# A graph network on one core: VectorE's scans and strided sums and products of a chunk, each issued as four instructions

## The edit

Every scan over a chunk (128 partitions x 896 elements) becomes four scans of 224 elements, which is eight features each. The strided sums and products of a chunk (the sum in `spread_rows`, the product with the edge weights in the pushes, the product with the edge weights in the last round) become four instructions of seven of the 28 columns each. The four are issued with no wait between them, and `done` waits for the last. The other strided writes into `msg` stay whole.

```diff
--- before.py
+++ after.py
@@ -881,6 +881,21 @@
             def copy(o, i_):
                 return V.tensor_scalar(o, i_, 1.0, None, ALU.mult)
 
+            def scan_rows(out_, km_, msg_):
+
+                n = W // 4
+                for q in range(4):
+                    ins = V.tensor_tensor_scan(out_[:, q * n:(q + 1) * n], km_[:, q * n:(q + 1) * n],
+                                               msg_[:, q * n:(q + 1) * n], 0.0, ALU.mult, ALU.add)
+                done(ins)
+
+            def by_columns(step):
+
+                n = CC // 4
+                for q in range(4):
+                    ins = step(slice(q * n, (q + 1) * n))
+                done(ins)
+
             for s in range(2):
                 copy(idxst[s][:, :], dst_i[:, s * CC:(s + 1) * CC]).then_inc(idx_staged, 1)
             done(V.tensor_tensor(keep[:, :], dprev, dst_i[:, :], ALU.is_equal))
@@ -1059,11 +1074,11 @@
             def spread_rows(rows, keep_on, i, c, n):
 
                 rv = v3(rows, AROW)
-                done(V.tensor_tensor(msg_tf, rv[:, :, 0:F], rv[:, :, F:AROW], ALU.add))
+                by_columns(lambda t: V.tensor_tensor(msg_tf[:, t, :], rv[:, t, 0:F], rv[:, t, F:AROW], ALU.add))
                 done(V.scalar_tensor_tensor(msg_ft[:, :, 0], keep_on[:, :], keep[:, bass.ds(i * 2 * CC + c * CC, 1)],
                                             msg_ft[:, :, 0], ALU.mult, ALU.add))
                 dve.wait_ge(km_ready, i * 2 + (n + 1))
-                done(V.tensor_tensor_scan(sq[:, :], km[c % 2], msg, 0.0, ALU.mult, ALU.add))
+                scan_rows(sq, km[c % 2], msg)
                 done(V.tensor_copy(keep_on[:, :], sq_ft[:, :, CC - 1]))
 
             def places(i, c, more):
@@ -1117,7 +1132,8 @@
                     dve.wait_ge(g_in[s], i * 16 + 16 * (PAIRS * (r - 1) + c // 2 + 1))
                     spread_rows(g[s][:, :], state, i, c, NCH * (r - 1) + c)
                     dve.sem_inc(g_free, 1)
-                    done(V.tensor_tensor(am, sq_tf, bc(wt[:, of(i, c)], F), ALU.mult))
+                    wb = bc(wt[:, of(i, c)], F)
+                    by_columns(lambda t: V.tensor_tensor(am[:, t, :], sq_tf[:, t, :], wb[:, t, :], ALU.mult))
                     dve.sem_inc(amsg_ready, 1)
                 dve.wait_ge(arow_free, i * 2 + (n + 1))
                 copy(aidxst[s][:, :], aidx[r][:, of(i, c)]).then_inc(aidx_staged, 1)
@@ -1174,7 +1190,7 @@
                                                 msg_ft[:, :, 0], ALU.mult, ALU.add))
                     dve.wait_ge(km_ready, i * 2 + (2 * NCH + n + 1))
                     dve.wait_ge(tout_free, i * 2 + (n + 1))
-                    done(V.tensor_tensor_scan(sc[s], km[s], msg, 0.0, ALU.mult, ALU.add))
+                    scan_rows(sc[s], km[s], msg)
                     done(V.tensor_copy(state[:, :], sc[s].rearrange("p (f t) -> p f t", t=CC)[:, :, CC - 1]))
                     dve.sem_inc(scan_done, 1)
 
@@ -1206,7 +1222,7 @@
                         done(V.tensor_scalar(xn, xn, 0.0, eps1, ALU.max, ALU.mult))
                         done(V.tensor_tensor(X, X, xn, ALU.add))
                     else:
-                        done(V.scalar_tensor_tensor(msg_tf, xn, 0.0, wb, ALU.max, ALU.mult))
+                        by_columns(lambda t: V.scalar_tensor_tensor(msg_tf[:, t, :], xn[:, t, :], 0.0, wb[:, t, :], ALU.max, ALU.mult))
                     if r != R0 + 1:
                         scan(c)
                     if r != R0 + 1 and c == NCH - 1:
```

## The program it belongs to

```python
# E = 50000 edges, sorted by dst; N = 100000 nodes; F = 32 features
h = relu(layernorm(x));  X = h
for _ in range(3):                                   # layer 0
    X = segment_sum(edge_weight[:, None] * X[src], dst, N)
x = x + X
h = relu(layernorm(x))                               # layer 1: two SAGE convolutions, 32 -> 64 -> 32
#   conv(y) = segment_mean(y[src], dst) @ W_l + b + y @ W_r,  relu between the two
x = x + conv2(relu(conv1(h)))
h = relu(layernorm(x))                               # layer 2
x = x + (1 + eps) * h + segment_sum(relu(h[src] + edge_attr_32), dst, N)
h = relu(layernorm(x))                               # layer 3
x = x + segment_sum(h[src] * edge_weight[:, None], dst, N)
```

## Where the time went without the edit

| what | value |
|---|---|
| median of 3 runs | 6432.73 us (6432.21 to 6436.02) |
| profiled execution, its time | 6393.95 us |
| profiled execution, its span | 6392.3 us |
| busy GpSimd / VectorE / TensorE / ScalarE | 4782.3 / 2584.3 / 1681.9 / 543.5 us |
| chain that ended last, by engine | GpSimd 52%, issue 25%, DMA 18%, VectorE 2% |
| stage 1750 to 2620 us (push 1): adds of GpSimd | 412 in 656.60 us; the median of all 1176 adds is 1.542 us; VectorE busy 158.13 us |
| stage 2640 to 3480 us (push 2): adds of GpSimd | 394 in 627.23 us; VectorE busy 160.03 us |
| stage 4050 to 4620 us (second round): gathers | 392 in 434.61 us; VectorE busy 277.88 us |
| stage 5200 to 5780 us (fourth round): gathers | 392 in 434.71 us; VectorE busy 400.11 us |

### One profiled run, no edit

One profiled execution on the slowest core, in us unless ns is written; L12 is line 12 of the kernel. 1 busy time (PEld: TensorE's weight loads), 2 busy tenths in 40 slices (PEclk: granted clock), 3 DMA queues, 4 the chain that ended last, 5 costly groups with the idle time before them and its releaser, 6 DMA issues.

```text
span 6392.3 us, 35352 instructions
## 1 busy us (share of the span) xinstructions
PE 1681.9 (26%) x7131; PEld 1259.0 (20%) x7131; DVE 2584.3 (40%) x3830; ACT 543.5 (9%) x820; POOL 4782.3 (75%) x3956
## 2 busy tenths in 40 slices
PE   3343122122133332232330233233313322331000
PEld 0012122112132332232230222222212212221000
DVE  6455233322121221121120677644446656776331
ACT  1000000000000000000000122111112211220000
POOL 7777888888867778677787777677667767774777
PEclk8775555555555555555555555566655655555555
DMA  8311111111122222222222222111111111112110
GB/s 318 122 36 36 19 19 19 12 19 12 7 35 25 25 25 8 30 31 20 25 14 18 67 69 69 53 44 43 43 45 46 46 40 54 57 55 68 44 44 18
DMA packets 306057, 284.96 MB, mean 45 GB/s; under 512 B 226682, under 2 KB 258720, under 8 KB 302800
## 3 DMA queue, kind: packets, MB, share of 16 engines
q0 software_dynamic: 257824, 63.70, 12.2%
q1 hardware_dynamic: 38240, 162.72, 7.0%
q10 hardware_dynamic: 9920, 57.84, 2.4%
HBM read 155.79 MB, written 135.96 MB: 46 GB/s over the span
## 4 chain that ended last, share of the span: by engine, by line
POOL 52%; issue 25%; DMA 18%; DVE 2%; POOLq 1%; PE 1%; ACT 0%; SPq 0%; DVEq 0%; ACTq 0%
POOL g L445 32%; DMA adds<-xs,aidxst 18%; POOL adds L483 14%; POOL out_dram L570 5%; POOL hid L467 1%; POOLq L483 0%; PE m L796 0%; DMA st<-adds,idx 0%; DMA sums<-carry,cidx 0%; PE m L732 0%; DVE late L1177 0%; POOLq L479 0%; DVE sq L1010 0%; DVE xc L1009 0%; DVE var L1011 0%
## 5 line engine op out<-in xcount | busy, mean ns | idle before, releaser
L483 POOL DMA_INDIRECT adds<-xs,aidxst x1176 | 1881.7, 1600 | 533.0 <-issue 342.7
L445 POOL DMA_INDIRECT g<-sums,idxst x1176 | 1279.4, 1088 | 380.4 <-issue 380.4
L790 PE MATMUL tp<-ident,srcst 128*128 128x128 f32 x1176 | 269.7, 393 | 1648.8 <-DVE srcst L882 1579.8
L796 PE MATMUL m<-xs 128*128 128x32 f32 x2352 | 510.5, 401 | 390.6 <-DVEq L1121 213.6
L796 PEld LDWEIGHTS m<-xs 128*128 128x128 f32 x2352 | 504.9, 332 | 402.9 <-DVEq L1121 220.3
L790 PEld LDWEIGHTS tp<-ident,srcst 128*128 128x128 f32 x1176 | 194.4, 200 | 1717.2 <-issue 1585.2
L445 POOL DMA_INDIRECT g<-adds,idxst x392 | 423.1, 1079 | 124.5 <-issue 124.5
L570 POOL DMA_INDIRECT out_dram<-g,idxst x392 | 397.4, 1014 | 150.9 <-issue 123.8
L732 PE MATMUL m<-hid,wts 128*128 128x512 f32 x448 | 318.0, 804 | 668.0 <-ACT hid L594 668.0
L467 POOL DMA_INDIRECT hid<-node_tab,hid x392 | 394.8, 1007 | 129.0 <-issue 119.1
L445 POOL DMA_INDIRECT g<-in_x_dram,idxst x392 | 389.2, 993 | 131.1 <-issue 131.1
(11 more groups left out here) (186 smaller groups left out, 2967.7 us busy)
## 6 DMA issues: line engine op xcount, KB each, us to landing
adds<-dl ACTq DMA_DIRECT2D x28, 896.0 KB, 5.5
g<-adds SPq DMA_DIRECT2D x28, 896.0 KB, 4.4
dl<-adds SPq DMA_DIRECT2D x28, 896.0 KB, 4.5
sums<-late SPq DMA_DIRECT2D x56, 448.0 KB, 2.5
adds<-xs,aidxst POOLq DMA_INDIRECT x1176, 3.0
g<-sums,idxst POOLq DMA_INDIRECT x1176
e<-sums SPq DMA_DIRECT2D x42, 448.0 KB, 3.4
adds<-late ACTq DMA_DIRECT2D x12, 1048.0 KB, 4.1
```

Of the source, the lines that this page charges most:

```text
L445: pool.indirect_dma_start(g[s][:, k * width:(k + 1) * width], None, tab, bass.IndirectOffsetOnAxis(idxst[s][:, k:k + 1], 0)).then_inc(g_fu ...
L483: pool.indirect_dma_start(adds[r][:, :], bass.IndirectOffsetOnAxis(aidxst[s][:, k:k + 1], 0), arow[s][:, k * F:(k + 1) * F], None, bounds_ ...
L790: ins = nc.tensor.transpose(dup[(s + q) % 2][:, u * P:(u + 1) * P], srcst[:, 4 * q + u:4 * q + u + 1].to_broadcast([P, P]), ident[:, :])
L796: ins = nc.tensor.matmul(m2[:, k * F:(k + 1) * F], sel[:, k * P:(k + 1) * P], amsg[:, k * F:(k + 1) * F], start=True, stop=True)
```

## On the chip

The kernel now needs 1.7% less time.

| what | before | after |
|---|---|---|
| median | 6432.73 us (6431.81 to 6436.02, 5 runs) | 6324.32 us (6322.68 to 6326.48, 5 runs) |
| profiled execution | 6393.95 us | 6322.68 us |
| busy GpSimd / VectorE | 4782.3 / 2584.3 us | 4677.3 / 2608.3 us |

The kernel is faster by 108.4 us, 1.7%: ratio 0.983, 95% interval 0.9819 to 0.9841. The profiled execution of before was quicker than its timed runs (6393.95 against 6432.73 us), so that the two traces differ by only 71 us.

The account below looks back on a forecast made before the run. GpSimd was taken to set the time in pushes and rounds. Savings of 98 x 0.45 + 84 x 0.2, 61 us, from 6432.7 us gave 6372 us, range 6325 to 6440 us.

Parts of the forecast that it names:

- That GpSimd sets the time and VectorE has idle time: Pushes and rounds: GpSimd issues indirect transfers one behind another and sets the time; VectorE is idle for much of each stage.
- That a transfer waits for the end of the running instruction: A gather that begins inside a long VectorE instruction waits for its end; 1176 gathers lose 144 ns each, 169 us.
- What is lost with whole instructions: Whole instructions hold up a gather by about 1.0 us (98, rounds) or share 41 us, 0.5 us each (84, pushes).
- What is left with four pieces: Pieces last about 0.55 us; about 0.55 us of loss stays in a round, 0.3 us in a push.
- What the additional starts cost VectorE: Three more starts per scan and strided instruction, about 0.1 us each, some 55 us of VectorE time, nearly all in idle time.
- The strongest way to the other side: GpSimd doesn't get in between closely following pieces; each of 182 groups blocks 0.25 us longer, about 6478 us; chance of slower 0.15.

## Looking back

### Why the prediction was right in direction and too small

The kernel took 6324.3 us; the forecast was 6372 us with a range of 6325 to 6440. So 108 us were saved where 61 were forecast, and the time lies just below the range. The main cause of the gain is that an indirect transfer that GpSimd starts while a VectorE instruction of this kind runs waits for the end of that one instruction. With whole scans and strided sums and products this cost the gathers of the rounds 97 us and the adds of the pushes 44 us; with four pieces 16 and 10 us are left, and GpSimd sets the end there, so that nearly all of it is saved. With the pieces in the rounds alone the kernel was 81.5 us faster than before, with the pieces in the pushes alone 33.9 us.

**That GpSimd sets the time and VectorE has idle time: right.** The chain of waits is GpSimd's for 53% after as for 52% before. VectorE's busy time rose by 24 us, from 2584.3 to 2608.3, while the kernel got faster.

**That a transfer waits for the end of the running instruction: right, but for the instruction's last part.** For 63 of 64 gathers that began inside a scan, the time over 944 ns was the rest of that scan less 0.19 us. With every scan done twice, whole, the next gather was caught by the second scan for 0.81 us, and the kernel took 69.7 us more than before; with every scan done twice in four pieces it was still 65.4 us faster than before. The Trainium skill, "SBUF — State Buffer" ("Who interferes with whom"), states that an instruction of VectorE with two inputs in SBUF contends with GpSimd instructions that read SBUF. For a VectorE instruction that is running, these traces agree: no gather that began inside a whole scan got through before its end, but for the 0.19 us. The same section of the Trainium skill tells of a probe in which `tensor_tensor` did not stall a DMA that GpSimd issues; here the product `sq<-xc,rs`, a `tensor_tensor` with both inputs in SBUF, lengthened the 119 gathers that began inside it by 0.37 us on average. With pieces there are exceptions at the very start: with every scan done twice in four, 12 of 171 gathers began 0.03 to 0.04 us into a group and lost nothing, and with halves 6 of 64 that began less than 0.01 us into the second half.

**What is lost with whole instructions: right.** It was put at 1.0 us for each of 98 instructions in the rounds and 0.5 us for each of 84 in the pushes. The trace of before, instruction by instruction, gives 97.2 / 98 = 0.99 and 43.6 / 84 = 0.52 us.

**What is left with four pieces: the step that failed.** It was put at 0.55 us in a round and 0.3 us in a push; it is 15.6 / 98 = 0.16 and 10.4 / 84 = 0.12 us. The forecast let every gather that meets a piece wait for half of it, 0.3 us, and gave up to two gathers to a group. The last 0.19 us of an instruction cost a gather nothing; that is a third of a piece of 0.55 us but a tenth of a whole scan, and the forecast left it out. And 1.1 gathers fell into a group of scans in the rounds (73 into 64), not two: 19 of them started so near the end of a piece that they lost nothing, and 54 lost 0.24 us on average, 12.8 us in all or 0.20 us for a group. How many fall in is partly luck, as it goes with where VectorE's work meets the gathers: with the scans alone in four, 95 gathers fell into the 64 groups, and 0.25 us were lost for each group. The strided groups came out lower still. With the measured remainders the same sum is 98 x 0.83 + 84 x 0.40 = 115 us, and the two parts of the change alone gave 81.5 + 33.9 = 115 us. The 108 us of the whole change were measured apart from these two, and its trace has slower DMA packets and longer idle time before the adds (562 us, with the pushes alone in four 529 us); that this takes the 7 us between the two was not tested.

**What the additional starts cost VectorE: too high, without effect.** It was put at 0.1 us each, 55 us in all. Four scans take 2.17 us where one took 2.02, and four strided sums 1.81 where one took 1.82: back to back, a start is hidden for the most part.

**The strongest way to the other side, that GpSimd doesn't get in between pieces that follow without a wait: it does.** A gather that met the four scans 0.78 us after their start took 1.12 us; had the group held it to its end it would have taken about 2.1 (it started 1.39 us ahead of the group's end; 1.39 - 0.19 + 0.94).

**The two traces set side by side would have misled.** They show push 1 at 796.1 us before and 792.8 us after, as if the adds' gain were swallowed by waits for landing. But the DMA was slower in the trace of after: packets of push 0, a stage that the change doesn't touch, took 50.4 ns on average, and 46.3 ns in that of before. With the pushes alone in four, in a trace where these packets took 46.3 ns too, pushes 1 and 2 took 775.9 and 780.7 us, where that of before has 796.1 and 798.7.

### What to carry to other kernels

Where GpSimd issues indirect transfers back to back and sets the time, look at how far the mean of such a transfer lies above its median, and at which VectorE instruction it ends after; cutting that instruction into pieces issued without a wait costs almost nothing (0.15 us for four scans here) and gives GpSimd a way in at each boundary. Where the two parts of the change in four pieces gave 115 us together, two pieces gave 89 us (77%), and the scans alone in four, the longest instructions, gave 94 us (82%). Before two traces are compared stage by stage, compare the packet times of a stage that the change doesn't touch: push 0, which has none of the changed instructions, took 1192.1 and 1193.2 us in the two traces, so its length alone didn't show that the DMA was slower, and its packets did (46.3 and 50.4 ns).

### What the runs showed of the hardware

- What counts is what VectorE does at the moment at which a gather starts. In the rounds of after, 12 gathers started up to 0.1 us ahead of a group of scans and took their 0.94 us; those that started inside a piece waited for its end, less 0.19 us. With every scan done twice in four, 12 gathers that started up to 0.044 us after the first piece of a group lost nothing either.
- The other way round no hold of a gather's length shows. In the rounds of before, 63 scans came up while a gather was under way: VectorE was idle for 0.03 to 0.32 us ahead of them, once for 0.57 us, though the gather takes 0.94 us. Most of that is not the gather's doing: in the last round of after, VectorE was idle for the same 0.21 us ahead of 12 scans although no gather was under way when it came free. The Trainium skill, "SBUF — State Buffer" ("SBUF: two separate sides"), has the holder keep the ports for its whole instruction; for GpSimd's gather these traces show no such hold on VectorE.
- Not every long VectorE instruction holds a gather. In the rounds of before, 54 gathers started inside one of the reductions (1.09 us) and 49 inside the sum with an input in PSUM (`xc<-m,wts`, 1.09 us), with more than 0.19 us of it to go, and none lost more than 0.01 us; nor did the 13 that started inside a copy out of PSUM of 1.79 us (`late<-m`). But 119 started inside the product `sq<-xc,rs` (1.09 us, both inputs in SBUF) and lost 0.37 us on average. Lines of the last round of before:

```profile
5351.67 0.94 POOL L445 DMA_INDIRECT g<-sums,idxst  x1 [0.30 <-issue]
5351.71 1.09 DVE L1011 TENSOR_REDUCE var<-sq 128x28 f32<-128x896 f32 x1
...
5353.54 1.09 DVE L1014 TENSOR_TENSOR sq<-xc,rs 128x896 f32<-128x896 f32 x1
5354.16 1.31 POOL L445 DMA_INDIRECT g<-sums,idxst  x1 [0.30 <-issue]
```
